# Two attention stages: loops written out, stack loads in five transfers, reordered SP and POOL streams, and score maxima taken one PSUM bank at a time

### What does this kernel compute?

```python
# stage 1: relative attention (rk, rv: tables by clipped distance, 64 to either side)
logits = einsum('bhqd,bhkd->bhqk', q, k) + einsum('bhqd,qkd->bhqk', q, rk)
w = softmax(logits)
out = einsum('bhqk,bhkd->bhqd', w, v) + einsum('bhqk,qkd->bhqd', w, rv)
x = x + out @ Wo.T + bo
# stage 2: plain attention
attn = softmax(einsum('bqhd,bkhd->bhqk', q, k) / sqrt(DK))
x = x + einsum('bhqk,bkhd->bqhd', attn, v) @ w_o + b_o
# stage 3: layernorm, router, experts
```

### Which lines change?

The four hardware loops of each attention stage become straight code. In plain attention a unit of the maxima is one bank: 64 units a head and four one-bank tiles in place of 32 units and two two-bank tiles, with another interleaving. In the relative stage one stack is loaded by five DMAs in place of nine (`K2`'s pieces lie in another row order and both k tables in one tensor), the denominators leave in one DMA in place of four, SyncE's and GpSimd's lists have other orders, and the lead, ring and turn constants are others.

```diff
-AHEAD = 12
-LEAD = 8
+AHEAD = 24
+LEAD = 7
-RC_TURN = 14
+RC_TURN = 30
-TURNS = 34
+UNITS, NPS = 64, 4
+TURNS = UNITS + 2
-ORDER = "assaOsaas"
+ORDER = "asasOassa"
...
-        psA = [ps(f"psA{n}", [P, 2, G]) for n in range(2)]
+        psA = [ps(f"psA{n}", [P, G]) for n in range(NPS)]
...
             # the same on SyncE, GpSimd, VectorE and ScalarE, in both stages
-            with dve.Fori(0, HEADS // U) as it:
+            for it in range(HEADS // U):
...
-                dve.reduce_max(pm[:, par, 2 * a:2 * a + 2], psA[w][:, :, :], AX.X).then_inc(s_am.h, 1)
-                if a == 31:
+                dve.reduce_max(pm[:, par, a:a + 1], psA[w][:, :], AX.X).then_inc(s_am.h, 1)
+                if a == UNITS - 1:
...
-                                if half == 0:
-                                    released(pe, t, n - 2)
-                                scores(body[n][1], half, w, p + 1, lambda k: it + k // U + 1)
-                                n, half = n + half, 1 - half
+                                released(pe, t, n - NPS)
+                                scores(body[n][1], w, p + 1, lambda k: it + k // U + 1)
+                                n += 1
...
-for _c, _at in reversed(tuple(enumerate((38, 50, 59, 98)))):
+for _c, _at in reversed(tuple(enumerate((38, 53, 83, 88)))):
...
-WX_STEPS = (9, 10, 10, 10, 11, 11, 12, 13, 13, 15, 17, 18, 18, 18, 19, 20)
+WX_STEPS = (8, 10, 10, 10, 12, 13, 13, 14, 14, 14, 15, 17, 21, 22, 22, 23)
-REL_AHEAD, REL_LEAD = 16, 6
+REL_AHEAD, REL_LEAD = 18, 7
-RC_REL = 32
-SUM_TURNS = (8, 15, 24, 27)
+RC_REL = 30
+SUM_TURNS = (10, 17, 23, 28)
...
-                for parts, dst, srcs in ((Q2, qs, [(qd, col, S, 0)]),
-                                         (K2, zs, [(kd[1], col64, S - 64, 0), (kd[0], col, S - 64, S - 64)])):
-                    for src, lo, n, to in srcs:
-                        for i, part in enumerate(parts):
-                            sp.dma_start(dst[at + i * DK:at + (i + 1) * DK, w, to:to + n].bitcast(F32),
-                                         src[part, bass.ds(row, DK), bass.ds(lo, n)]).then_inc(done[w].h, 16)
+                q0, k0 = qd.offset + h * DK * T + b * S, kd.offset + h * DK * T + b * S + 64
+                far, two, last = S - 64, at + 2 * DK, at + PR
+                sp.dma_start(qs[at:two, w, :].bitcast(F32), bass.AP(qd.tensor, q0, [[T, DK], [0, 2], [1, S]])
+                             ).then_inc(done[w].h, 16)
+                sp.dma_start(qs[two:last, w, :].bitcast(F32), bass.AP(qd.tensor, q0 + D * T, [[T, DK], [1, S]])
+                             ).then_inc(done[w].h, 16)
+                for side in range(2):
+                    sp.dma_start(zs[at:two, w, side * far:(side + 1) * far].bitcast(F32),
+                                 bass.AP(kd.tensor, k0 + side * (D * T - 64), [[T, DK], [2 * D * T, 2], [1, far]])
+                                 ).then_inc(done[w].h, 16)
+                sp.dma_start(zs[two:last, w, 0:2 * far].bitcast(F32).rearrange("r (s c) -> r s c", s=2),
+                             bass.AP(kd.tensor, k0, [[T, DK], [D * T - 64, 2], [1, far]])).then_inc(done[w].h, 16)
...
-                for c in range(4):
-                    row = 32 * c + DK
-                    sp.dma_start(den_d[:, c * G:(c + 1) * G].rearrange("(a u) q -> a u q", a=1),
-                                 ob[row:row + 1, :, :]).then_inc(s_dw.h, 16)
-                s_dw.wait(sp, 64 * (n + 1))
+                sp.dma_start(den_d.rearrange("u (c q) -> c u q", c=4), ob[DK:P:32, :, :]).then_inc(s_dw.h, 16)
+                s_dw.wait(sp, 16 * (n + 1))
...
             # SyncE, one head of the relative stage
-                    load_stack(t + 1, p + 1, 64, s_qe, STEPS * t)
+                    if p == 2:
+                        load_v(t + 2, 4 * (t + 2))
                     write_r(t + 2, p, 0)
+                    write_r(t + 2, p, 1)
                     write_p(t, p, 0)
-                    write_r(t + 2, p, 1)
+                    write_p(t, p, 1)
                     read_p(t, p, 0)
                     read_r(t + 2, p, 0)
-                    write_p(t, p, 1)
+                    load_stack(t + 1, p + 1, 64, s_qe, STEPS * t)
+                    read_r(t + 2, p, 1)
                     write_r(t + 2, p, 2)
                     read_p(t, p, 1)
                     write_r(t + 2, p, 3)
-                    if p == 2:
-                        load_v(t + 2, 4 * (t + 2))
-                    read_r(t + 2, p, 1)
-                    read_r(t + 2, p, 3)
+                    write_p(t, p, 3)
                     write_p(t, p, 2)
                     if p % 2 == 0:
                         gather_denominators(t, n)
-                    write_p(t, p, 3)
+                    read_r(t + 2, p, 2)
                     read_p(t, p, 2)
-                    read_r(t + 2, p, 2)
+                    read_p(t, p, 3)
+                    read_r(t + 2, p, 3)
                     send_m(t + 1, p + 1)
-                    read_p(t, p, 3)
+                    if p % 2 == 0:
+                        spread_reciprocals(n)
...
             # GpSimd, one head of the relative stage
-                    lay_v(t + 1, p + 1, it + 1 + (p + 1) // U)
                     join_p(t, p, 0)
                     join_p(t, p, 1)
+                    lay_v(t + 1, p + 1, it + 1 + (p + 1) // U)
+                    fold_p(t, 0)
                     part_r(t + 2, 0)
-                    fold_p(t, 0)
                     join_p(t, p, 2)
                     join_p(t, p, 3)
+                    part_r(t + 2, 1)
                     fold_p(t, 1)
-                    part_r(t + 2, 1)
+                    part_r(t + 2, 2)
                     fold_p(t, 2)
                     fold_p(t, 3)
-                    part_r(t + 2, 2)
```

More of the change, by code:

```diff
@@ L405 @@
 K2 = (0, 1, 0)
-AHEAD = 12
-LEAD = 8
+AHEAD = 24
+LEAD = 7
 EVAC = 22
-RC_TURN = 14
+RC_TURN = 30
 STEPS = 16
 BANKS = 64
-TURNS = 34
+UNITS, NPS = 64, 4
+TURNS = UNITS + 2
 F_STEP, M_STEP = 2, 11
-ORDER = "assaOsaas"
+ORDER = "asasOassa"
 def body_turns():
-    out, halves = [], 0
+    out, units = [], 0
     for k in range(STEPS):
@@ L430, in body_turns @@
             elif item == "a":
[L431 to L434, removed]
+                out.append(("A", AHEAD + units))
+                units += 1
+    assert len(out) == TURNS and units == UNITS
     return out
@@ L453, in plain_attention @@
     units = [n for n, (kind, _) in enumerate(body) if kind == "A"]
-    first = [("A", a) for a in range(32)] + [("M", None)] + [("A", 32 + a) for a in range(AHEAD)]
+    first = [("A", a) for a in range(UNITS)] + [("M", None)] + [("A", UNITS + a) for a in range(AHEAD)]
     PT = len(first)
-    A0, NA = 32 + AHEAD, 32
+    A0 = UNITS + AHEAD
     NPR = 16
@@ L509, in a_no @@
         def a_no(t, n):
-            return A0 + NA * t + sum(m < n for m in units)
+            return A0 + UNITS * t + sum(m < n for m in units)
         def slot(i):
@@ L617, in _ @@
             lay_v(0, 0)
-            with pool.Fori(0, HEADS // U) as it:
+            for it in range(HEADS // U):
                 for p in range(U):
@@ L642, in split_m @@
                 s_mq.wait(dve, 16 * NP2 * t)
-                src = psA[w][0:NT, 0, 0:P]
+                src = psA[w][0:NT, 0:P]
                 dve.tensor_copy(mrow[:, 0, :], src).then_inc(s_mh.h, 1)
@@ L650, in keep_head @@
                 s_fm.wait(dve, t + 1)
-                dve.tensor_copy(ob[:, (p - 1) % U, :], psA[w][:, 0, :]).then_inc(s_nf.h, 1)
+                dve.tensor_copy(ob[:, (p - 1) % U, :], psA[w][:, :]).then_inc(s_nf.h, 1)
             def invert(n):
@@ L667, in _ @@
                 if kind == "A":
-                    reduce_turn(a, n % 2, a, 0)
+                    reduce_turn(a, n % NPS, a, 0)
                 else:
-                    split_m(0, n % 2)
-            with dve.Fori(0, HEADS // U) as it:
+                    split_m(0, n % NPS)
+            for it in range(HEADS // U):
                 for p in range(U):
@@ L674, in _ @@
                     for n, (kind, a) in enumerate(body):
-                        w = (PT + n) % 2
+                        w = (PT + TURNS * t + n) % NPS
                         if kind == "A":
@@ L685, in _ @@
                             invert(it)
-            keep_head(HEADS, 0, PT % 2)
+            keep_head(HEADS, 0, (PT + TURNS * HEADS) % NPS)
             invert(HEADS // U)
@@ L707, in _ @@
                 exp(0, i)
-            with act.Fori(0, HEADS // U) as it:
+            for it in range(HEADS // U):
                 for p in range(U):
@@ L717, in _, with scores @@
         def _(pe):
-            def scores(a, half, w, p, loaded):
-                k, a = p + a // 32, a % 32
-                if a == 0 and half == 0:
+            def scores(a, w, p, loaded):
+                k, a = p + a // UNITS, a % UNITS
+                if a == 0:
                     s_qz[k % U].wait(pe, 16 * NLD * loaded(k))
[L723 to L727, removed]
```

(65 more changed lines are left out.)

8 lines of the change are left out of this document (2 added, 6 removed).

### What did one profiled run look like?

The page is one execution under the profiler, slowest core; times in us unless marked ns, Lnnn a source line. Parts: engine busy times, 40 slices in busy tenths (PEclk is TensorE's granted clock), DMA queues, the critical chain, the costliest instruction groups (busy, mean ns, idle before and its releaser), DMA issues. The chain is left out here.

```text
span 4903.5 us, 90470 instructions
## 1 busy us (share of the span) xinstructions
PE 4163.6 (85%) x26888; PEld 2168.5 (44%) x26888; DVE 3684.1 (75%) x6647; ACT 3011.5 (61%) x5838; POOL 1451.2 (30%) x1418
## 2 busy tenths in 40 slices
PE   3769898989989898989655999999999999669997
PEld 1434444444444444444333333333333333469997
DVE  2678777787877777777357888888888888557775
ACT  0217777677767676767211578778778778236665
POOL 0025555465655555555300000000000000333332
PEclk9959998898989898989777899999999999779999
DMA  3656666566656666656545323223233322566664
GB/s 99 230 106 158 143 144 143 136 153 142 155 133 151 137 150 142 149 126 149 162 149 168 49 41 47 39 42 47 40 42 44 47 39 40 140 200 175 175 175 118
DMA packets 512569, 579.13 MB, mean 118 GB/s; under 512 B 71976, under 2 KB 451928, under 8 KB 502000
## 3 DMA queue, kind: packets, MB, share of 16 engines
q1 hardware_dynamic: 453568, 489.90, 44.7%
q10 hardware_dynamic: 38656, 58.73, 3.2%
q0 software_dynamic: 19824, 24.52, 3.2%
HBM read 365.10 MB, written 210.95 MB: 117 GB/s over the span
## 5 line engine op out<-in xcount | busy, mean ns | idle before, releaser
L1325 ACT ACTIVATE ra_p<-ra_psS 128x512 f32<-128x512 f32 x2051 | 1106.9, 604 | 565.7 <-PE ra_psS L1398 465.6
L633 DVE TENSOR_REDUCE pa_pm<-pa_psA 128x2 f32<-128x1024 f32 x1068 | 1261.6, 1220 | 175.5 <-PE pa_psA L724 175.3
L1232 DVE TENSOR_REDUCE ra_pm<-ra_psA 128x1 f32<-128x896 f32 x1072 | 1165.8, 1088 | 236.6 <-PE ra_psA L1358 179.8
L698 ACT ACTIVATE pa_p<-pa_psS 128x512 f32<-128x512 f32 x2054 | 1068.4, 602 | 287.3 <-PE pa_psS L747 264.9
L1358 PE MATMUL ra_psA<-ra_zs,ra_qs 48*128 48x512 f32 x2144 | 833.7, 479 | 179.7 <-DVE ra_rst L1251 113.5
L747 PE MATMUL pa_psS<-pa_qs,pa_zs 50*128 50x512 f32 x2056 | 807.5, 471 | 96.0 <-ACT pa_p L698 81.9
L724 PE MATMUL pa_psA<-pa_zs,pa_qs 48*128 48x512 f32 x2136 | 839.0, 477 | 50.5 <-DVE pa_recb L664 29.9
L1398 PE MATMUL ra_psS<-ra_qs,ra_zs 50*128 50x512 f32 (+3 forms) x2182 | 781.5, 439 | 48.4 <-ACT ra_p L1325 43.3
L747 PEld LDWEIGHTS pa_psS<-pa_qs,pa_zs 50*128 50x128 f32 x2056 | 349.0, 188 | 658.6 <-ACT pa_p L698 618.3
L1429 PE MATMUL ra_psO<-ra_p,ra_vs 128*32 128x512 f32 (+3 forms) x6400 | 600.9, 482 | 0.0
L1398 PEld LDWEIGHTS ra_psS<-ra_qs,ra_zs 50*128 50x128 f32 x2182 | 378.4, 200 | 451.2 <-ACT ra_p L1325 319.2
(11 more groups left out here) (250 smaller groups left out, 5295.2 us busy)
## 6 DMA issues: line engine op xcount, KB each, us to landing
relative_rows<-ra_rst SPq DMA_DIRECT2D x136, 512.0 KB, 5.1
ra_blk<-window_rows SPq DMA_DIRECT2D x128, 512.0 KB, 4.6
mo_w_raw<-ffn_W SPq DMA_DIRECT2D x58, 1024.0 KB, 5.6
ra_dl<-relative_rows SPq DMA_DIRECT2D x136, 256.0 KB, 4.2
window_rows<-ra_pc SPq DMA_DIRECT2D x128, 256.0 KB, 5.2
pa_qs<-q_halves SPq DMA_DIRECT2D x210, 128.0 KB, 5.6
pa_zs<-kl_halves SPq DMA_DIRECT2D x210, 128.0 KB, 6.9
ra_qs<-q_halves SPq DMA_DIRECT2D x204, 128.0 KB, 4.4
```

The source lines that it names most:

```text
L633: dve.reduce_max(pm[:, par, 2 * a:2 * a + 2], psA[w][:, :, :], AX.X).then_inc(s_am.h, 1)
L698: act.activation(pr[:, i % NPR, :], psS[:, slot(i), :], ACT.Exp).then_inc(s_ex.h, 1)
L1232: dve.reduce_max(pm[:, q, i, 2 * left:2 * left + 1], psA[w][:, lo:lo + 2 * G - P], AX.X).then_inc(s_far.h, 1)
L1325: act.activation(dst, psS[:, slot(i), :], ACT.Exp if kind == "E" else ACT.Copy).then_inc(s_cp.h, 1)
```

### What were the times without the change?

| what | value |
|---|---|
| median of 3 runs | 4886.3 us |
| the profiled execution's own time | 4905.31 us |
| its span | 4903.5 us |
| mean granted TensorE clock | 0.897 |
| relative attention, about 300 to 2400 us: PE / DVE / ACT busy in 800 to 1200 us | 352.70 / 303.09 / 273.56 of 400 us, clock 0.88, DMA share 0.64 |
| plain attention, about 2700 to 4150 us: PE / DVE / ACT busy in 3200 to 3800 us | 554.03 / 519.53 / 470.29 of 600 us, clock 0.97, DMA share 0.30 |

### Did it help?

Change in run time: -4.7%.

The changed kernel takes 4665.66 us (median of 4 runs, 4648.84 to 4679.92) against 4896.95 us for the kernel before beside it (4 runs): a ratio of 0.9526, 95% interval 0.9468 to 0.9584. It is 231 us faster, outside the forecast range of 4740 to 4900 us.

What follows compares the result with a forecast made beforehand. The prediction took TensorE to bound both attention stages. It summed about -15 us in plain and about -55 us in relative attention to -70 us, giving 4816 us, range 4740 to 4900 us.

Steps and rivals of the forecast that it cites:

- TensorE bounds both stages.: Both attention stages: TensorE is the bound, busy 88% of a relative stretch and 92% of a plain one; VectorE and ScalarE mostly wait.
- Written-out loops give back ScalarE's issue waits, 18 us in plain and 23 us in relative attention.: Both attention stages: straight code removes ScalarE's waits for issue at loop turns, 18.1 us in plain and 23.1 us in relative.
- The copy of the relative scores waits 70 us for its write, and most of that comes back: 50 us.: Relative attention: the copy waits 70.5 us for the write that should have emptied its buffer; 50 us of that returns.
- The second write ahead of the probabilities and four fewer issues a stack bring it.: Relative attention, transfer list: write_r(1) ahead of the probabilities and four fewer issues a stack recover 50 us.
- VectorE gets 67 to 209 us more in plain attention and fills up without passing TensorE.: Plain attention: single reductions add 67 to 209 us to VectorE, against 170 us idle; it probably doesn't pass TensorE.
- Finer tiles give back a few microseconds.: Plain attention: four small tiles free PSUM earlier and give back a few us.
- the forecast for plain attention: Plain attention: 18 us back from loops, a few more from finer tiles, some lost to VectorE, about -15 us.
- Slower, 4940 us, if reductions don't overlap and the new list costs 30 us.: Strongest way to slower: VectorE bounds plain attention, 39 us more; new SP order gives back 30 us; slower by over 1%: 0.10.

### Why was the prediction wrong?

The main cause of the gain is that TensorE no longer stands still in relative attention, and runs at half clock far less. Of 231 us, 194 lie in that stage, where TensorE's idle time fell from 231.7 to 90.1 us. Counted in windows of 2 us over nearly the whole stage, its standing time (idle time where it is busy for less than 60% of the window) fell from 125 to 8 us and its time at a granted clock of 0.5 from 399 to 123 us. The 117 us of standing leave 77 us for 276 us less at half clock and for all else. Two things made the stops:

- **The loops' turns.** With the eight loops written out and nothing else, the kernel went from 4903.49 to 4783.81 us (ratio 0.9767), and relative attention from 2120.8 to 2031.5 us. With ScalarE's loop alone put back into the changed kernel it went to 4742.96 us (0.9675 instead of 0.9526). The loops of the other engines were not put back.
- **SyncE's list.** With its old order put back into the changed kernel (and two-bank tiles in plain attention, which left that stage at 1475.1 us), the kernel took 4789.75 us (0.976) and relative attention 127 us more. Two moves alone in straight code brought 4783.81 down to 4715.34 us: the next stack's load goes behind the first two writes of the relative scores, and the reciprocals go ahead of the load after that. The same two moves undone in the changed kernel cost 63 us of the stage, so they are shown in both directions.

Step by step:

- *TensorE bounds both stages.* Right, but "busy" was taken for "at full speed". The table of the kernel before had a clock of 0.88 in relative attention and 0.97 in plain, and the sum never used it.
- *Written-out loops give back ScalarE's issue waits, 18 us in plain and 23 us in relative attention.* This step failed. The waits were the right place, but a turn of the loops costs what it does to TensorE: in relative attention 12.8 us (89 us over 7 turns) and in plain attention 6.3 us (44 over 7), against 3.3 and 2.6 us in ScalarE's row. In plain attention 2.9 us of standing and half of 9.3 us at half clock a turn would make 7.5 us, somewhat more than measured. ScalarE's loop alone, put back into the changed kernel, cost 29 us in relative and 33 us in plain attention, 1.9 and 1.5 times its issue waits there (15.3 and 22.5 us); the rest came with the loops of the other engines, which the sum put at nothing.
- *The copy of the relative scores waits 70 us for its write, and most of that comes back: 50 us.* The place was right and the wait vanished, but this step failed too, in its size and in what was to bring it about. The whole list is worth 127 us in the changed kernel, and the two moves 63 us by the profile and about 58 us by the ratios (0.9645 against 0.9526).
- *The second write ahead of the probabilities and four fewer issues a stack bring it.* They don't. With both in place and only the two moves undone, VectorE still waited 15 times, 43.5 us, for the write; with neither, the two moves in straight code left no such wait. Five transfers and single banks in straight code with old lists and constants took 4749.48 us against 4783.81, 34 us less. The write came late because it stood behind a store that waits for a round trip and behind all nine loads of a stack; the prediction counted on fewer loads, and not on the write getting ahead of them.
- *VectorE gets 67 to 209 us more in plain attention and fills up without passing TensorE.* The size was a little high: 60 us more, and 89 us of idle time are left. The 692 ns for 512 columns were those of a copy; a reduction took 682 ns. Reductions that follow directly overlap by 77 ns, where 69 was estimated, so a pair came every 1237 ns on average and not every 1384.
- *Finer tiles give back a few microseconds.* Single banks gave 3 us under the old interleaving and nothing (1475.1 and 1475.9 us) under the new one. What the forecast for plain attention left out is the new interleaving, which costs 15 to 19 us: straight code -44, single banks -3, interleaving +19, together the -28 measured against -15 forecast. That this stage came out near its forecast is thus in part luck: two misses of opposite sign.
- *Slower, 4940 us, if reductions don't overlap and the new list costs 30 us.* Neither happened. The two prices don't add up to 4940 either: 4886 + 39 + 30 is 4955, and 4914 with the 41 us that the loops were to bring taken off.

Left open: what each of the other three loops contributes to the 60 us of relative attention that ScalarE's didn't bring back; how the last step, from 1993 us (straight code with the two moves) to 1927 us, divides among five transfers, GpSimd's list, the rest of SyncE's and the constants; and what decides whether the clock falls, since in the changed kernel short waits of 0.9 us in all were followed by half clock in 16 heads and not in 14. No run separated the half clock from the stop that precedes it. Its price is worked out from single executions, between nothing and 0.46 us for each microsecond at half clock in relative attention.

### What carries over to other kernels?

Price a TensorE stop of several microseconds by what follows it, too: read the granted clock beside the busy share, and count up to half of the time at half clock as lost (here mostly between a quarter and a half). A hardware loop's turn on an engine that TensorE waits for is such a stop, and costs more than the 3 us in the engine's own row. In a queue that is worked in order, put the transfer that empties a two-deep buffer ahead of loads that are needed later and of waits for a round trip.

### What did the runs show of the hardware?

- A turn of ScalarE's loop delays its next instruction by up to 3.7 us; it is charged to issue. With the loops alone written out those rows, 10,329 executed instructions and 1.0 MB of instruction fetch went.
- Behind a gap of 4.0 us a 512-column matmul took 0.79 us instead of 0.39, and in one case the granted clock stayed at 0.50 through two whole 10 us windows in which TensorE was 94 and 100% busy.
- In the changed kernel's relative attention the clock fell to half 16 times, each time behind short waits of TensorE that add up to 0.9 us in 4 us; in 14 other heads it stayed at 1.00 behind the same waits.
- VectorE's back-to-back PSUM reductions of 512 columns (682 ns each) overlap by about 77 ns; all 2136 together come 618 ns apart on average.
- Two-bank and one-bank PSUM tiles of the same total size gave nearly the same plain stage: 1460.3 and 1456.9 us under one interleaving, 1475.1 and 1475.9 us under the other.
